# A decoder layer: the decay split into a head's part and a row's part, and the tail of the scan reordered

### What is the reference?

```python
def step(carry, inp):
    z, s = carry
    u_t, dt_t, k_t, Bz_t, Bx_t, Cz_t, Cx_t = inp
    dtE = dt_t[:, :, None, None]
    S = 1.0 / (1.0 + dt_t[..., None] * k_t[..., None] + (dt_t * dt_t)[..., None] * A)
    z = S[..., None] * (z - dtE * A[None, :, :, None] * s + dtE * (Bz_t[..., None] * u_t[:, :, None, :]))
    s = s + dtE * z + dtE * (Bx_t[..., None] * u_t[:, :, None, :])
    y = jnp.einsum('bhn,bhnd->bhd', Cz_t, z) + jnp.einsum('bhn,bhnd->bhd', Cx_t, s)
    return ((z, s), y)
...
x = _layernorm(x + _L0_attn_ref(x, ...))        # conv, SiLU, the scan above, gate, W_out
x = _layernorm(x + _L0_xattn_ref(x, ctx, ...))  # softmax attention over 154 context rows
x = _layernorm(x + _L0_ffn_ref(x, ...))         # 15 experts, top 3, and a shared one
```

### Which lines change?

The matrix with exp(A_log) and the eight rate products of TensorE are gone. In their place 1 + dt*k + dt*dt*A is written as (1 + dt*k) * (1 + A*q), with q = dt*dt / (1 + dt*k) (q and A are both kept negative). The head's part, the product of 1/(1 + dt*k) over the steps of a chunk, is computed once for all sequences in the prologue on VectorE, stored, and multiplied into the channel factors and the transitions. The row's part is loaded: q is broadcast over the rows of a head, 2 MB into `winv`, and ScalarE takes Ln(1 + A*q) in place, at the end of the prologue and at the end of each iteration for the next one. The widths go to memory in whole rows, and a copy from memory to memory turns them into step order, in each iteration for the next. The order changes in the second half of the scan: the ratio casts for BZ move ahead, the value blocks of the second half stand between the outputs of the first half, the spread of states comes right behind, the coefficients are scaled later, and keys and values of the attention move behind the mix. Some parts are left out below.

```diff
-    act = [("w", g) for g in range(G)] + bc(0, 20)
+    act = bc(0, 20)
...
-        def load_coef(sp, slot, u):
-
+        def turn_rows(sp, slot, k, u):
+
+            plain = scr_rows[bass.ds(slot * 32 + (160 * k + 16 * u), 16), :].rearrange("(s h) (t c) -> h s t c", h=HG, c=NC)
+            for h in range(HG):
+                row = (2 * k + u) * HG + h
+                sp.dma_start(scr_coef[row, :].rearrange("(t s c) -> s t c", s=UG, c=NC),
+                             plain[h]).then_inc(turned_rows[u], 16)
+
+        def load_coef(sp, u):
+
+            sp.wait_ge(turned_rows[u], 16 * 2 * HG)
             for k in range(2):
                 for h in range(HG):
+                    row = (2 * k + u) * HG + h
                     sp.dma_start(coef[32 * h:32 * h + 32, k, u * UT:(u + 1) * UT],
-                                 scr_coef[bass.ds(slot * 16 + (2 * k + u) * 4 + h, 1), :]
-                                 .to_broadcast([NS, UT])).then_inc(coef_loaded[u], 16)
+                                 scr_coef[row:row + 1, :].to_broadcast([NS, UT])).then_inc(coef_loaded[u], 16)
...
-        def load_wk(sp, slot):
-            sp.dma_start(wk, scr_wk[bass.ds(slot * 64, 64), :]).then_inc(wk_loaded, 16)
+        def load_rates(sp, slot):
+
+            rows = scr_rate[bass.ds(slot * 32, 32), :].rearrange("(g h) t -> h g t", h=HG)
+            for h in range(HG):
+                sp.dma_start(winv[32 * h:32 * h + 32, :].rearrange("p (g t) -> p g t", g=G),
+                             rows[h].unsqueeze(0).to_broadcast([NS, G, T])).then_inc(rates_loaded, 16)
+
+        def log_rates(act):
+
+            act.wait_ge(rates_loaded, 16 * HG)
+            for g in range(G):
+                act.activation(winv[:, g * T:(g + 1) * T], winv[:, g * T:(g + 1) * T], ACT.Ln,
+                               bias=unit_sb[:, :], scale=neg_a[:, g:g + 1]).then_inc(rates_done, 1)
...
                 else:
+                    sp.dma_start(dt_sb[rows, 0:TH],
+                                 scr_decay[bass.ds(slot * 32, 32), first:first + TH]).then_inc(late_loaded, 16)
                     sp.dma_start(dt_sb[rows, TH:2 * TH],
                                  scr_ext[bass.ds(slot * 32, 32), NC + first:NC + first + TH]).then_inc(late_loaded, 16)
...
-        def store_rows(queue, b, k, u, done):
-
-            queue.wait_ge(dt_steps, (DT_STEPS - 4, DT_STEPS)[k])
-            for s in range(UG):
-                row = 32 * b + 16 * u + 4 * s
-                first_row = 16 * b + (2 * k + u) * 4
-                queue.dma_start(
-                    scr_coef[first_row:first_row + 4, :].rearrange("h (t s c) -> h t s c", s=UG, c=NC)[:, :, s, :],
-                    by_step((wide_d, wide_c)[k][row:row + 4, :])).then_inc(done, 16)
+        def store_rows(sp, k):
+
+            sp.wait_ge(dt_steps, (DT_PAIRS, DT_BOTH)[k])
+            sp.dma_start(scr_rows[160 * k:160 * k + 128, :], (wide_d, wide_c)[k]).then_inc(plain_rows[k], 16)
...
-                store_rows(sp, 0, 0, 0, first_rows[0])
-                store_rows(sp, 0, 1, 0, first_rows[0])
-                sp.wait_ge(first_rows[0], 16 * 2 * UG)
-                load_coef(sp, 0, 0)
-                sp.dma_start(scr_wk[0:32, :], wide_k[0:32, :]).then_inc(first_wk, 16)
-                sp.dma_start(scr_wk[32:64, :], wide_q[0:32, :]).then_inc(first_wk, 16)
-                sp.dma_start(scr_ext[0:32, :], dt_ext[0:32, :]).then_inc(first_wk, 16)
-                store_rows(sp, 0, 0, 1, first_rows[1])
-                store_rows(sp, 0, 1, 1, first_rows[1])
-                sp.wait_ge(first_wk, 48)
-                load_wk(sp, 0)
+                for k in range(2):
+                    store_rows(sp, k)
+                    sp.wait_ge(plain_rows[k], 16)
+                    turn_rows(sp, 0, k, 0)
+                load_coef(sp, 0)
+                sp.wait_ge(dt_steps, DT_RATES)
+                sp.dma_start(scr_rate[0:128, :], wide_q).then_inc(first_widths, 16)
+                sp.dma_start(scr_ext[0:128, :], dt_ext).then_inc(first_widths, 16)
+                for k in range(2):
+                    turn_rows(sp, 0, k, 1)
+                sp.wait_ge(dt_steps, DT_STEPS)
+                sp.dma_start(scr_decay[0:128, :], decay_ext).then_inc(first_widths, 16)
+                sp.wait_ge(first_widths, 48)
+                load_rates(sp, 0)
                 load_factors(sp, 0)
                 load_last(sp, 0)
-                sp.wait_ge(first_rows[1], 16 * 2 * UG)
-                load_coef(sp, 0, 1)
+                load_coef(sp, 1)
...
-                dve.tensor_tensor(wide_q, widths, widths, ALU.mult).then_inc(dt_steps, one(dt_steps))
+                assert made(dt_steps) == DT_PAIRS
+                dve.reciprocal(log_p, widths).then_inc(dt_steps, one(dt_steps))
                 dve.wait_ge(dt_drained, 2)
-                dve.scalar_tensor_tensor(out=wide_k, in0=sig_k, scalar=K_MAX, in1=widths,
-                                         op0=ALU.mult, op1=ALU.mult).then_inc(dt_steps, one(dt_steps))
-                dve.reciprocal(log_p, widths).then_inc(dt_steps, one(dt_steps))
                 after()
                 dve.scalar_tensor_tensor(out=log_p, in0=sig_k, scalar=K_MAX, in1=log_p,
                                          op0=ALU.mult, op1=ALU.add).then_inc(dt_steps, one(dt_steps))
                 after()
                 dve.tensor_tensor(wide_c, log_p, dt_ext[:, 0:T], ALU.mult).then_inc(dt_steps, one(dt_steps))
+                assert made(dt_steps) == DT_BOTH
+                dve.scalar_tensor_tensor(out=wide_e, in0=sig_k, scalar=K_MAX, in1=widths,
+                                         op0=ALU.mult, op1=ALU.mult).then_inc(dt_steps, one(dt_steps))
+                dve.scalar_tensor_tensor(out=wide_q, in0=widths, scalar=-1.0, in1=widths,
+                                         op0=ALU.mult, op1=ALU.mult).then_inc(dt_steps, one(dt_steps))
+                after()
+                dve.tensor_scalar(wide_e, wide_e, 1.0, None, ALU.add).then_inc(dt_steps, one(dt_steps))
+                after()
+                dve.reciprocal(wide_e, wide_e).then_inc(dt_steps, one(dt_steps))
+                after()
+                dve.tensor_tensor(wide_q, wide_q, wide_e, ALU.mult).then_inc(dt_steps, one(dt_steps))
+                assert made(dt_steps) == DT_RATES
+                for t in range(1, L):
+                    after()
+                    dve.tensor_tensor(wide_e[:, t * NC:(t + 1) * NC], wide_e[:, t * NC:(t + 1) * NC],
+                                      wide_e[:, (t - 1) * NC:t * NC], ALU.mult).then_inc(dt_steps, one(dt_steps))
+                after()
+                dve.tensor_copy(decay_ext[:, T:T + NC], wide_e[:, T - NC:T]).then_inc(dt_steps, one(dt_steps))
+                dve.tensor_tensor(decay_ext[:, T + NC:T + 2 * NC], wide_e[:, T - NC:T], widths[:, T - NC:T],
+                                  ALU.mult).then_inc(dt_steps, one(dt_steps))
                 assert made(dt_steps) == DT_STEPS
...
                 head_silu(act)
-                for b in range(2, B):
-                    for k in range(2):
-                        for u in range(U):
-                            store_rows(act, b, k, u, other_rows)
+                log_rates(act)
                 scale_coef(act, 1)
...
+                    for k in range(2):
+                        turn_rows(sp, b + 1, k, 0)
                     sp.wait_ge(main_steps, MAIN_STEPS * UG)
-                    load_coef(sp, b + 1, 0)
+                    load_coef(sp, 0)
                     sp.wait_ge(rn_steps, RN_STEPS * U)
                     sp.wait_ge(phi_done, 2 * U)
                     load_factors(sp, b + 1)
                     load_last(sp, b + 1)
-                    sp.wait_ge(state_steps, CHAIN_STEPS)
-                    load_wk(sp, b + 1)
-                    sp.wait_ge(late_loaded, 16 * 10)
-                    sp.wait_ge(wk_loaded, 16)
+                    for k in range(2):
+                        turn_rows(sp, b + 1, k, 1)
+                    sp.wait_ge(late_loaded, 16 * 16)
...
-                    def rates():
-                        for g in range(G):
-                            ring_a(("w", g), wsel_sb[0:64, g * 128:g * 128 + 128], wk)
...
                     def kt_and_cast(g):
 
                         kt(g, 0)
-                        rn_cast(g + 1, BZ, 0)
                         rn_cast(g + 1, CX, 0)
                         kt(g, 1)
-                        rn_cast(g + 1, BZ, 1)
                         rn_cast(g + 1, CX, 1)
+
+                    def states_and_cast(g):
+
+                        rn_cast(g + 2, BZ, 0)
+                        chunk_inputs(g)
+                        rn_cast(g + 2, BZ, 1)
...
-                    rates()
                     for i in range(16):
                         bc(i)
...
                     attend(0)
-                    chunk_inputs(0)
+                    states_and_cast(0)
...
                     attend(1)
-                    chunk_inputs(1)
```

(170 more changed lines are left out.)

### What did one profiled run look like?

How to read it: one execution, slowest core, us unless ns; L and a number is a source line. 1 busy time by engine, 2 the same in 40 slices (tenths; PEclk the granted TensorE clock), 3 DMA queues, 4 the chain that set the end, 5 groups by cost and what they waited for, 6 DMA issues and landing times. The chain is left out here.

```text
span 1389.3 us, 41172 instructions
## 1 busy us (share of the span) xinstructions
PE 1073.2 (77%) x17956; PEld 645.1 (46%) x17956; DVE 952.3 (69%) x2337; ACT 548.5 (39%) x1102; POOL 43.6 (3%) x93
## 2 busy tenths in 40 slices
PE   1079987866959897876878989786696989787687
PEld 0023555644624455554553455464462445565454
DVE  5775757857866746775787575685786674777578
ACT  2145432444325441435434633244432544233533
POOL 0000100002000100000200000000200010000020
PEclk7569996756968896665896998575696999766579
DMA  4631003005011103001401101200501101300230
GB/s 123 113 73 57 33 22 67 8 3 159 1 50 46 32 18 86 3 8 41 119 8 57 61 17 35 54 8 3 159 1 50 48 30 28 75 7 4 74 86 8
DMA packets 37955, 65.09 MB, mean 47 GB/s; under 512 B 19585, under 2 KB 27266, under 8 KB 34050
## 3 DMA queue, kind: packets, MB, share of 16 engines
q1 hardware_dynamic: 33538, 62.05, 16.4%
q10 hardware_dynamic: 4224, 0.26, 0.3%
HBM read 59.93 MB, written 2.70 MB: 45 GB/s over the span
## 5 line engine op out<-in xcount | busy, mean ns | idle before, releaser
L842 PE MATMUL bank<-NT,kappa_sb 32*32 32x32 f32 x8192 | 130.3, 227 | 44.7 <-issue 44.6
L842 PEld LDWEIGHTS bank<-NT,kappa_sb 32*32 32x32 f32 x8192 | 122.5, 145 | 56.6 <-issue 45.0
L741 PE MATMUL bank<-vP,wbc_sb 128*128 128x512 f32 x256 | 147.2, 658 | 1.0 <-ACT coef L1017 1.0
L727 PE MATMUL bank<-dX_sb,wsel_sb 64*128 64x512 f32 x64 | 57.1, 1073 | 105.7 <-PEq L689 66.0
L742 PE MATMUL bank<-vP,wbc_sb 128*128 128x512 f32 x256 | 138.1, 623 | 0.0
L507 DVE TENSOR_TENSOR NT<-NT,prod 128x256 f32<-128x256 f32 x279 | 118.5, 425 | 6.7
L499 DVE TENSOR_TENSOR prod<-NT,coef 128x256 f32<-128x256 f32 x279 | 118.0, 423 | 5.6 <-PEq L694 1.3
L818 PE MATMUL bank<-eye_sb,kappa_sb 128*32 128x128 f32 x2048 | 90.7, 333 | 5.5 <-issue 4.5
L1567 ACT ACTIVATE room<-bank,um_sb 128x512 f32<-128x512 f32 x68 | 46.7, 686 | 112.3 <-PE bank L1495 112.3
L818 PEld LDWEIGHTS bank<-eye_sb,kappa_sb 128*32 128x32 f32 x2048 | 74.4, 153 | 26.8 <-issue 19.8
L727 PEld LDWEIGHTS bank<-dX_sb,wsel_sb 64*128 64x128 f32 x64 | 19.2, 313 | 138.7 <-issue 116.2
(11 more groups left out here) (213 smaller groups left out, 1862.2 us busy)
## 6 DMA issues: line engine op xcount, KB each, us to landing
coef<-scr_coef SPq DMA_DIRECT2D x80, 256.0 KB, 8.2
wbc_sb<-in_Wbc SPq DMA_DIRECT2D x32, 512.0 KB, 3.6
NT<-in_fc1T SPq DMA_DIRECT2D x8, 1024.0 KB, 6.5
NT<-in_fc2T SPq DMA_DIRECT2D x4, 896.0 KB, 8.7
vP<-in_xT SPq DMA_DIRECT2D x8, 256.0 KB, 2.7
NT<-in_xT SPq DMA_DIRECT2D x1, 1024.0 KB, 5.1
xres<-in_x SPq DMA_DIRECT2D x4, 256.0 KB, 3.3
out_x<-room SPq DMA_DIRECT2D x4, 256.0 KB, 2.3
```

The costliest lines, as they stand in the source:

```text
L727: pe.matmul(P[k % 2][:, :], weights, moving, start=True, stop=True).then_inc(a_full, 1)
L741: pe.matmul(o[:, :], wbc_sb[:, slot, c, 0, :], vP[:, 0, :], start=True, stop=False)
L842: last = pe.matmul(o[r, ch * L:ch * L + L], kappa[r, :], q[r, :], start=(j == 0), stop=(j == 1))
```

### What were the times without the change?

| what | before |
|---|---|
| median time of the runs | 1389.21 us |
| profiled execution: own time, span | 1390.94 us, 1389.3 us |
| TensorE matmul busy | 1073.2 us (77%) |
| VectorE busy | 952.3 us (69%) |
| ScalarE busy | 548.5 us (39%) |
| rate products (L727): 64 matmuls of 64x512 | 57.1 us busy, 1073 ns each |
| mean granted TensorE clock | 0.768 |
| a load of 512 KB of Wbc, issue to landing | 3.6 us |
| a store of 256 KB of the output, issue to landing | 2.3 us |
| first load of the coefficients (2 MB), from its first issue to its reader | 28.28 to 39.96 us |
| a table load of ScalarE | 1.28 us |

### Faster or slower?

The edit cost 1.8% of the run time.

The change made the kernel slower: 1408.86 us (median of 4 runs, 1406.25 to 1412.44) against 1387.1 us (1375.66 to 1390.17) for the kernel before beside it, a ratio of 1.0184 with a 95% interval of 1.0147 to 1.0221.

What follows compares the result with a forecast made beforehand. The prediction took TensorE to set the pace at each iteration's start, with waits of ScalarE and VectorE in the tail. It summed 4 x (11 + 9) + 4 = 84 us saved, so 1305 us, range 1284 to 1336.

Steps and rivals of the forecast that it cites:

- The earlier ratio casts and a shorter prologue may give some 4 us in all.: Second half of the scan and prologue: moving BZ's casts ahead and shortening the prologue together save some 4 us in all.
- The first Wbc product should start near 406 us.: Iteration start: without the eight rate products, TensorE starts with Wbc near 406 us instead of 419.8, gaining 13.8 us.
- That exposes about 3 us.: Iteration end: logarithms moved there keep ScalarE until near 401.4 us, while the store lands near 398.3; about 3 us exposed.
- So 11 us are left per iteration: Iteration head: the 13.8 us gained at the first Wbc product, less about 3 us exposed by the logarithms.
- I take 9 us per iteration.: Tail: reordering shortens ScalarE's 12.85 us and VectorE's 11.21 us waits, less about 2 us root delay; 9 us per iteration.
- the 2 us that keys and values behind the mix were to cost: Tail, after the mix: attention keys and values placed there delay the normalisation's root by about 2 us.
- The way named as strongest to a slower kernel: Rates and coefficients loads outlast the feed-forward part, holding the barrier 23.4 us per iteration against 20 gained: 1399 us; slower 0.03.

Runs made afterwards that it cites:

- the decay split alone: The changed kernel with casts, tail and ScalarE's order put back as before the change; 1376.11 us, ratio 1.0011 to the kernel before.

### Why was the prediction wrong?

The prediction was 1305 us, faster, with a range of 1284 to 1336; the kernel takes 1408.86 us, 1.84% more than before. The main cause is the early ratio casts, small matmuls over 32 contracted rows that spread ratios of the norms over the rows of a group, for two quantities, BZ and CX. Sending half of them ahead parts pairs that TensorE had run at the same time, and all casts together take 113.3 us where they took 67.3, 11.5 us more per iteration. With the casts alone put back, the changed kernel takes 0.9864 of the time of the kernel before; with the early casts it takes 1.0184.

The forecast was added up from a gain of 44 us at the head of the iterations, 36 in the tail, and 4 for the casts and the prologue. Worked out from the ratios, as shares of 1374.4 us (the kernel before, beside these runs), the runs give nothing at the head (1.5 us lost, within the noise), a gain of 20 in the tail and a loss of 44 by the casts. So two terms were off by 45 to 48 us each and the tail by 16, and only the casts made the kernel slower than before.

- "The earlier ratio casts and a shorter prologue may give some 4 us in all." This is the step that failed first. The earlier casts stood in the sum only as a gain, and what their new neighbours cost was put at nothing. A half of BZ's cast and a half of CX's read different strips of 32 rows and write different banks; side by side, the two (four records in the trace) took 0.70 us, and 1.45 us when the neighbours are the two halves of one cast. A half alone took 0.69 us. The change sends BZ ahead and leaves CX behind, so that four groups of an iteration need four lone pieces each in place of two pairs, which is an estimated 1.4 us per group at the full clock (4 x 0.69 less 2 x 0.70), and more where the granted clock is 0.50 and a lone half takes 1.22 us. The trace of the kernel before showed the price: one of its groups has a lone half at 0.69 us and the two halves of one cast at 1.45. The Trainium skill, "TensorEngine Tiling (Array Packing)", section Tiling Modes, says that different tiles of the array can load weights and multiply in parallel; the trace agrees, with 0.70 against 1.45 us.
- That this is the cause, and not the new place, two runs show. At the old places with only the pairs parted, the kernel is at 1.0142; at the early places with the pairs kept, at 0.9949. Among the four kernels that differ in the casts alone, the casts' busy time and the ratio rise together: 70.1 us and 0.9864, 83.6 us and 0.9949, 105.1 us and 1.0142, 113.3 us and 1.0184. From the first to the last that is 43.2 us of casts and, with 0.0320 of 1374.4 us, 44 us of time. That these two are equal is in part chance: TensorE's whole busy time rose by 61.0 us (1034.2 to 1095.2), 15.2 of them in the products with Wbc, whose granted clock fell. The early casts alone on the kernel before give 1.0205, and there these products grew by 2.7 us only.
- "The first Wbc product should start near 406 us." It started at 407.6, and the mean stage before it fell from 17.6 to 6.0 us per iteration. The mechanism and the size were right.
- "That exposes about 3 us." The time from the store to the next loads rose from 4.2 to 7.3 us per iteration, as forecast.
- "So 11 us are left per iteration" was wrong by all of it: with the decay split alone the kernel takes 1.0011 (0.9976 to 1.0046) of the time of the kernel before. The sum took the head's gain to last to the end of the iteration. In that run's trace the stage before the first product is 11.0 us shorter (6.6 us), the boundary 3.1 us longer, and the stages between the first Wbc product and the mix come to 230.6 us where they were 225.0, most of it (3.4 us) ahead of the second half's norms and at the end of the block (2.0 us). Between the first and the second norms the loss went with the granted clock: the first two iterations took 4.3 and 6.5 us longer there, at 0.88 and 0.86 where it had been 0.95 and 0.92, and the third and fourth, at 0.93 both times, 0.4 and 0.1 us. Over the whole kernel TensorE's work without the rate products took 1033.2 us where it had taken 1016.1 (1073.2 less 57.1). These traces do not give the whole account: that of the kernel before is of an execution of 1390.94 us, that of the split of 1381.68, so they still show a gain of 9 us that the executions side by side do not. No run isolates the rest; it stays open.
- The tail: "I take 9 us per iteration." With the casts at their old places, the new order of the tail, with three steps of ScalarE moved ahead of it, brought the ratio from 1.0011 to 0.9864, 5 us per iteration; with the early casts the tail alone is worth 6.4 us (1.037 to 1.0184). Between the two kernels with the casts at their old places, the time from group 7's queries to the mix fell from 47.8 to 39.3 us, and that from the mix to the sum of the experts' base rose from 39.3 to 41.5, the 2 us that keys and values behind the mix were to cost. The mechanism was right, the size too large.
- The way named as strongest to a slower kernel, rates landing too late, did not come about: ScalarE began its logarithms 1.3 us after the root's end, behind a table load of 1.28 us, without a wait for the loads.

### What carries over to other kernels?

Before matmuls with few contracted rows are moved, look in the trace whether their neighbours on TensorE run at the same time: a merged row of four that takes as long as a row of two is the sign. Such an order is a resource; move the pair or leave it. And a gain at the head of a stage is not yet a gain of the whole: here 11 us at the head of each iteration came to nothing at its end, and TensorE's granted clock was lower in every execution.

### What was not expected of the hardware?

- Four records of 32x256 float32 matmuls on two strips of 32 rows take 0.70 us at the full clock when strips and banks alternate, and 1.45 us when the two halves for one bank follow each other. In the second order the kernel also waits with the second half for the first, so the runs do not tell the bank from the wait. The Trainium skill, the same page, section Restrictions and Gotchas, says that different row tiles cannot access the same PSUM bank at once; no run here separates this from the wait.
- Behind the products over the heads (32x32 matmuls) the granted clock of TensorE was 0.50 (1.2 GHz) in the stretch shown above: two pairs of casts took 1.22 us each there, and 0.70 us each between the key transposes of the kernel before, where it was 1.00.
